# Moving VectorE's head maximum ahead of the wait for gathered rows, and the slice weights and x2 ahead of the search

**Profile.** One profiled execution on the slowest core, in us unless ns is written; L12 is line 12 of the kernel. 1 busy time (PEld: TensorE's weight loads), 2 busy tenths in 40 slices (PEclk: granted clock), 3 DMA queues, 4 the chain that ended last, 5 costly groups with the idle time before them and its releaser, 6 DMA issues.

```text
span 4202.4 us, 39832 instructions
## 1 busy us (share of the span) xinstructions
PE 2672.7 (64%) x7792; PEld 1478.5 (35%) x7792; DVE 2958.4 (70%) x5413; ACT 1837.4 (44%) x5388; POOL 3062.0 (73%) x3252
## 2 busy tenths in 40 slices
PE   2454446756567666676676766677666766566677
PEld 1222223433334333343333433344333433334435
DVE  6766667866778667777667677776677767778643
ACT  3444444544445454445454454444444444433220
POOL 6777777777777777777777777777777777777740
PEclk7666666666777777676686766766677776778777
DMA  7555555556555565555555656555655555555542
GB/s 234 177 160 180 165 158 170 169 173 198 175 176 184 192 196 174 175 181 184 193 184 170 197 180 196 176 176 182 198 187 185 175 194 184 168 168 189 178 126 83
DMA packets 342741, 747.28 MB, mean 178 GB/s; under 512 B 73195, under 2 KB 189551, under 8 KB 326128
## 3 DMA queue, kind: packets, MB, share of 16 engines
q0 software_dynamic: 153600, 419.64, 33.5%
q1 hardware_dynamic: 170480, 291.64, 19.9%
q10 hardware_dynamic: 18432, 33.56, 2.1%
HBM read 660.67 MB, written 83.89 MB: 177 GB/s over the span
## 4 chain that ended last, share of the span: by engine, by line
POOL 28%; PE 15%; ACT 13%; issue 13%; DVE 10%; DMA 9%; DVEq 6%; ACTq 3%; SPq 2%; POOLq 0%
POOL sb_gathered L568 28%; DVE sb_agg L740 6%; DMA sb_sw_cur<-turned_weights 5%; DVEq L742 5%; ACT sb_mask L966 5%; PE bank L1127 4%; ACT sb_expo L975 3%; DMA sb_gathered<-normed_table,sb_indices 2%; ACTq L946 2%; PE bank L1199 1%; ACT sb_mask L969 1%; DMA sb_xn_t<-normed_table 1%; PE bank L1130 1%; PE bank L1219 1%; ACTq L968 1%
## 5 line engine op out<-in xcount | busy, mean ns | idle before, releaser
L568 POOL DMA_INDIRECT sb_gathered<-normed_table,sb_indices x3200 | 3050.2, 953 | 994.2 <-issue 987.5
L740 DVE TENSOR_REDUCE sb_agg<-sb_gathered 128x256 f32<-128x6400 f32 x128 | 1402.6, 10958 | 0.0
L975 ACT ACTIVATE sb_expo<-bank,sb_head_neg 128x64 f32<-128x64 f32 x1024 | 304.5, 323 | 1503.5 <-DVE sb_head_neg L716 1503.2
L1199 PE MATMUL bank<-sb_gnn_w,sb_h_t 128*128 128x256 f32 x1024 | 459.7, 626 | 514.7 <-ACT sb_h_t L1013 514.7
L1199 PEld LDWEIGHTS bank<-sb_gnn_w,sb_h_t 128*128 128x128 f32 x1024 | 309.7, 317 | 621.3 <-ACT sb_h_t L1013 555.7
L966 ACT ACTIVATE sb_mask<-sb_adj_t 128x2048 bf16<-128x2048 int32 x128 | 508.8, 3975 | 37.0 <-DMA sb_adj_t<-in_adj 37.0
L1127 PE MATMUL bank<-sb_mix,sb_sw_cur 128*128 128x256 f32 x896 | 322.9, 524 | 45.8 <-DMA sb_sw_cur<-turned_weights 24.5
L1219 PE MATMUL bank<-sb_wlog,sb_xn_t 128*128 128x512 f32 x512 | 311.2, 739 | 60.6 <-ACT sb_xn_t L1026 60.6
L1148 PE MATMUL bank<-sb_sw,sb_xn 128*128 128x512 f32 x512 | 344.2, 810 | 0.0
L1138 PE MATMUL bank<-sb_mask,sb_pack 128*128 128x256 bf16 x1024 | 199.4, 361 | 227.0 <-ACT sb_mask L969 204.4
L712 DVE TENSOR_TENSOR sb_out_t<-sb_x_back,bank 128x256 f32<-128x256 f32 x112 | 46.8, 417 | 329.9 <-PE bank L1130 329.9
(11 more groups left out here) (203 smaller groups left out, 3890.5 us busy)
## 6 DMA issues: line engine op xcount, KB each, us to landing
sb_adj_t<-in_adj SPq DMA_DIRECT2D x128, 1024.0 KB
sb_gathered<-normed_table,sb_indices POOLq DMA_INDIRECT x3200
turned_weights<-sb_swt_out ACTq DMA_DIRECT2D x128, 256.0 KB, 4.6
sb_sw_cur<-turned_weights SPq DMA_DIRECT2D x112, 256.0 KB, 8.1
sb_x_t<-in_x SPq DMA_DIRECT2D x128, 128.0 KB, 7.7
sb_xn_t<-normed_table SPq DMA_DIRECT2D x128, 128.0 KB, 7.7
x_rows<-sb_x SPq DMA_DIRECT2D x128, 128.0 KB, 2.7
sb_ln_x<-in_x SPq DMA_DIRECT2D x112, 128.0 KB, 7.2
```

Of the source, the lines that this page charges most:

```text
L568: pool.indirect_dma_start(out=gathered[:, s, k * C:(k + 1) * C], out_offset=None, in_=tables[own], in_offset=bass.IndirectOffsetOnAxis(ap= ...
L740: v.tensor_reduce(agg[:, :], gathered[:, s, :].rearrange("p (k c) -> p c k", k=S), AX_X, ALU.max).then_inc(gather_free, 1)
L975: last = nc.scalar.activation(expo[:, cols], bank[5][:, cols], ACT.Exp, bias=head_neg[:, h:h + 1], accum_out=head_sum[:, h:h + 1])
L1199: mm(bank[4][:, 0:C], h_t[:, k, :], wg[:, k, :], start=(k == 0), stop=False)
```

**Starting point.**

| | before |
|---|---|
| median of 3 runs | 4213.26 us (4213.23 to 4221.88) |
| profiled execution, its own time | 4204.25 us |
| profiled execution, span | 4202.4 us |
| GpSimd busy | 3062.0 us, 73% |
| VectorE busy | 2958.4 us, 70% |
| TensorE busy | 2672.7 us, 64% |
| ScalarE busy | 1837.4 us, 44% |
| mean granted TensorE clock | 0.706 of full speed |

**Reference program.**

```python
# layer 0, x: (8, 2048, 256), adj: (8, 2048, 2048) int32
xn = _layernorm(x)
scores = where(adj != 0, -arange(2048), -inf)
vals, idx = top_k(scores, 25)                 # the first 25 neighbours of each node
agg = xn[idx].max over the 25 rows            # (with 0 as a floor if there are at most 25)
x = x + relu(concat([xn, agg]) @ W + b)       # x2 in the kernel
xn2 = _layernorm(x)
xm = xn2 @ W_x.T + b_x                        # 8 heads of 64
sw = softmax((xm @ W_slice.T + b_slice) / temp)   # slice weights, 64 slices for each head
st = sum over nodes of fx * sw, normalised by sum of sw   # fx = xn2 @ W_fx.T + b_fx
ot = _hydra(st)                               # a small state space block on 64 slices
x = x + (ot spread back by sw) @ out_w.T + out_b
```

**Patch.** On VectorE `head_maxima(n - 1)` and a drain go to the front of the slot, ahead of the wait for the rows of tile n. `slice_weights(n - 1)` goes to where `head_maxima` stood, and the search (`top32`) goes behind x2 and its moments. ScalarE copies the turned slice weights (`keep_turned`) ahead of the mask, where it did so behind the mask and `normalise1`. TensorE turns and sums the slice weights (`add_slices`) ahead of packing the mask.

```diff
@@ VectorE, pair @@
+                    if exists(n - 1):
+                        head_maxima(n - 1)
+                    v.drain()
                     v.wait_ge(rows_gathered[s], 16 * S * (p + 1))
                     if exists(n + 2):
                         table_indices(s)
...
                     if exists(n - 1):
-                        head_maxima(n - 1)
+                        slice_weights(n - 1)
                     if exists(n + 4):
                         make_keys(n + 4)
                     if exists(n + 2):
                         maximum_floor(s)
-                    if exists(n + 4):
-                        top32(by_segment, by_column)
-                    elif exists(n + 3):
-                        top32(by_column)
-                    if mixing:
-                        mix_steps(b, i, s, 1)
-                    if exists(n - 1):
-                        slice_weights(n - 1)
...
                     v.bn_aggr(mv2[:, :], stats2[:, :]).then_inc(ln2_var_ready, 1)
+                    if exists(n + 4):
+                        top32(by_segment, by_column)
+                    elif exists(n + 3):
+                        top32(by_column)
+                    if mixing:
+                        mix_steps(b, i, s, 1)
                     if exists(n + 4):
                         unpack_segments()
@@ ScalarE, pair @@
                                          ).then_inc(h_ready, 1)
+                    if exists(n - 1):
+                        keep_turned(n - 1, 1 - s, p - 1 + s)
                     if exists(n + 5):
                         make_mask(n + 5)
                     for slot, q in to_normalise(p, s, prepare):
                         normalise1(2 * q + slot, slot, q)
                     if mixing:
                         mix_steps(b, i, s, 1)
-                    if exists(n - 1):
-                        keep_turned(n - 1, 1 - s, p - 1 + s)
                     act.wait_ge(ln2_var_ready, n + 1)
@@ TensorE, pair @@
                     mm(bank[4][:, 0:C], ones[64:65, :], wg_b, start=False, stop=True).then_inc(gnn_psum, 1)
+                    if exists(n - 1):
+                        add_slices(n - 1, 1 - s)
                     if finish:
                         pe.wait_ge(out_ready, ending[-1][0] + 3)
                     if exists(n + 5):
                         pack_bits(n + 5)
...
                     if mixing:
                         mix_steps(b, i, s, 1)
-                    if exists(n - 1):
-                        add_slices(n - 1, 1 - s)
-
                     pe.wait_ge(xn2_ready, n + 1)
```

**Predicted.** GpSimd was taken to bound the kernel before, a serial chain after: 127 tiles of 36.7 us give 4660, less 80 (last batch), plus 90 (small block), 70 (first tile) and 125 (end), about 4870 us, between 4650 and 5030.

**Outcome.** New time over old: 1.227, so slower.

The changed kernel took 5167.21 us (median of 4 runs, 5162.76 to 5172.28) where the kernel before took 4213.24 us: 1.227 times as long (95% interval 1.2254 to 1.2288), or 954 us more. The profiled execution has a span of 5170.5 us and a mean granted TensorE clock of 0.634 (before 0.706).

What follows compares the result with a forecast made beforehand.

Steps and rivals of the forecast that it cites:

- GpSimd's pace (31.6 us a tile) as the bound before: Before the change, GpSimd's 3200 gathers and the gaps behind them bound the kernel: 4044 us, 31.6 us a tile.
- One chain from reduction to reduction, with the mask later: Head maximum before the reduction makes one serial chain per tile; the mask waits for the product with W and the turning.
- The sum of the chain, 36.7 us a tile: Step times from one reduction to the next add to 36.7 us, 5.1 above GpSimd's pace, so GpSimd begins to wait.
- the logits: Chain term: 3.1 us a tile at the high TensorE clock, up to 5.9 at the low one, put at 3.8.
- The small block (+90 us): The steps of the small block add some 90 us to the chain's total over the tiles.
- The last batch (-80 us): The last batch, without `normalise1` and at its end without masks, saves some 80 us.
- the first tile (70): The first tile adds 70 us to the chain's total.
- the end (125): The end of the kernel, behind the last reduction, adds 125 us.
- A wrong overlap: The product that finishes a tile, about 5 us, was taken to run beside the reduction and left out of the sum.
- The way to the other side (about 4210 us, logits ready before the rows): Rival: logits mostly precede the rows, GpSimd still sets the pace, 3.1 us leave the end; within 0.2% had chance 0.04.

**Why the direction and the cause were right and the size was too small.**

**What made the kernel slower.** The change makes one serial loop of each tile: the reduction has to wait for the logits of the tile before it, and the mask, which stands ahead of those logits in ScalarE's order, has to wait for the product with W and the turned slice weights. The loop takes 39.25 us in a tile followed in the trace and 38.96 in the mean, where GpSimd needs 31.6 us for its 25 gathers, so GpSimd stands 855.0 us waiting for the reduction to free a buffer. The two moves work together. With ScalarE's copy of the turned weights alone put behind the mask again, the changed kernel took 4332.8 in place of 5167.2 us; with the head maximum alone behind the reduction again, 4796.7; with both back, and TensorE's order as well, 4277.6. Against this last one, the head maximum in front (with TensorE's new order) costs 55 us, the turned copy in front (with TensorE's new order) 519, and all together 890. No run has the turned copy in front without TensorE's new order: the copy needs the turning, and packing, which stood ahead of the turning, needs the mask.

A part of 315 us is in neither move alone, and spare time under GpSimd's pace explains it. The first batch, which has no small block and no finished tiles, shows this best. Its 16 steps from reduction to reduction took 488.7 us with both moves out, 505.4 with the head maximum in front, 487.4 with the turned copy in front, and 593.9 with both (the last three with TensorE's new order). There the late mask by itself costs nothing, since that loop still fits under GpSimd's pace; with the reduction in the same loop it doesn't. For the later batches this is argued from the lengths of the loops.

**GpSimd's pace (31.6 us a tile) as the bound before: right.** The gathers kept their 954 ns, and the loss appeared as GpSimd's idle time, 994.2 to 1940.7 us.

**One chain from reduction to reduction, with the mask later: right.** In the trace the links follow each other within 0.1 us. The mask started 8.0 us behind the copy of h, where it had started at once.

**The sum of the chain, 36.7 us a tile: this step failed, above all by the logits.** The 127 steps from reduction to reduction took 4947.5 us, where the forecast's terms (127 tiles of 36.7, the small block, the last batch) give 4671. The term that was most wrong is the logits, put at 3.8 us. Their groups of matmuls were busy for 610.5 us after (428.3 and 182.2), 4.77 us a tile; that is 123 us over 127 tiles, of the 300 us by which the forecast of 4870 fell short of the profiled 5170.5. Before, they were busy for 467.7 us (311.2 and 156.5), 3.65 a tile, and the forecast stayed near that mean.

In the tile of 39.25 us, forecast then measured: reduction 11.0 and 10.9; floor, transposes and copy of h 1.7 and 1.9; product, bias and turning 6.1 and 6.1; mask 6.0 and 5.8; `normalise1` 3.0 and 3.0; turned copy, normalisation, transposes and their copy 4.2 and 4.8; logits 3.8 and 5.8; head maximum and indices 0.9 and 1.0. This tile is one of the slow ones: in 38 of 127 tiles the logits took over 5.5 us. Three stretches of it (from:to, length, busy us and count of PE, PEld, DVE, ACT and POOL, then granted clock, DMA share and GB/s) are the wait for the normalisation, the logits, and the product with the turning:

```profile
2592.80:2595.40 2.60, 0.00 (x1) 0.01 (x1) 0.00 (x0) 2.27 (x7) 1.99 (x3) 0.50 0.49 147
2596.60:2602.30 5.70, 5.70 (x7) 2.12 (x8) 0.00 (x0) 0.00 (x0) 4.18 (x6) 0.50 0.96 322
2576.90:2583.00 6.10, 6.08 (x15) 4.24 (x16) 1.55 (x5) 0.00 (x0) 4.64 (x5) 0.50 0.37 103
```

TensorE stood idle and then ran the logits at 0.50 of full speed, the lower of its two levels (1.2 GHz). In the last slot of the kernel before, the same logits ran at 1.00 and took 3.0 us. Over the whole kernel the mean granted clock fell from 0.706 to 0.634. The Trainium skill, "TensorE: Matmul & The Clock Gate", section "What's actually happening", says that the clock is throttled by default and that activity releases it; the trace agrees, with 0.50 behind an idle stretch.

**The small block (+90 us): near. The last batch (-80 us) saved less, and the first tile (70) and the end (125) took more.** A full batch in the steady part took 634.8 us between the starts of its reductions (about 503 before). Its first nine steps, with the small block, took 38.1 to 45.6 us, together about 14 us over nine plain ones of 39.2; for seven batches that is near the 90 us forecast. The last batch took 564.6 us for its 15 steps, where the forecast's terms give 15 x 36.7 - 80 = 470, or 483 with its share of the small block. Against the first 15 steps of a steady batch, 600.4 us, the missing `normalise1` and masks saved 36 us, not 80.

A wrong overlap took part of that back. The forecast had the product that finishes a tile run beside the reduction, at no cost, which holds where a slot finishes one tile. The last five slots of the last batch finish three each, and two of the three products came behind the reduction: in one slot at 4860.18 and 4865.74, behind a reduction that ended at 4859.30. From the end of the reduction to the end of the copy of h these slots took 9.5 to 12.6 us in place of 1.8, 44 us together. The start up to the first reduction took 82.4 us, the last reduction 10.9 and the end behind it 129.7, together 28 us more than the 70 and 125 of the forecast. The logits, these five slots, the start and the end make some 195 of the 300 us. The range up to 5030 had room for the logits, but not for all of it; the rest, in the smaller terms and the slots of the small block, was not divided further.

**The way to the other side (about 4210 us, logits ready before the rows): did not occur.** VectorE waited 1121.8 us for logits, in 121 of 128 tiles.

**Busy shares didn't show the cause.** The Trainium skill, "Perfetto Trace Analysis", section "Identifying the Most-Contended Engine", has the engine with the highest occupancy optimized first. After the change GpSimd, TensorE and VectorE have 59%, 58% and 57%, and neither GpSimd's gather (954 ns) nor VectorE's reduction (10.9 us) took longer than before. Here the measurement differs from that rule: the time lies in the order of a chain over TensorE, ScalarE and VectorE, and moving one step of ScalarE, which is busy for 36%, took 834 us out of it without taking out an instruction.

**What to carry to other kernels.**

Before a wait is moved to the front of an in-order engine's slot, write down the loop from that wait back to itself, through every engine, and add it up; a move that shortens the path of one tile can make the loop between tiles longer. Look at what stands behind a step that is brought forward: the copy of the turned weights took under 2 us, but its wait held up a 6 us mask that could have run at once. When a move makes a chain serial, give its matmuls a range that reaches to their time at TensorE's lower clock: the logits took 5.8 us at that level and 3.0 at the higher one, and their mean rose from 3.65 to 4.77 us.

**What the runs showed of the hardware that was not expected.**

A lower clock came with the longer loop: TensorE ran the same 7792 matmuls in 3003.2 busy us after the change, against 2672.7 before, at 0.634 in place of 0.706 of full speed. With the turned copy put behind the mask again the mean was 0.675. The four matmuls of the logits' product took 3.78 us together at the low level and 1.98 us at the high one.

Moving VectorE's slice weights and x2 in front of its search, which adds no instruction but a drain, cost 70 us by itself (4277.6 against 4208.0 us); VectorE then stood 535.8 us in front of x2, where it had stood 101.0 us.
